# A cross attention written out in time slots: spread, layer norm, last split and value tiles in other slots, and five of thirteen key tiles scaled by ScalarE

## The chip, the cores and the metric

The kernel runs on one core of a Trainium2 chip. Its time is the device time of one execution in microseconds (us); three executions of the kernel before took 3275.10, 3276.64 and 3279.44 us (median 3276.64). PE is TensorE's matmul, PEld its weight load, DVE VectorE, ACT ScalarE, POOL GpSimd, SP the engine that issues all DMAs here.

## The reference

A decoder of six layers for 8 sequences of 256 rows and 256 channels; each layer is `x = layernorm(x + layer(x))`. The change lies in the second, cross attention to 1601 context rows per sequence, with 16 query heads of 128 channels that share 4 key and value heads:

```python
q = rmsnorm((x @ Wq + bq) by head, qn_w)
k = rmsnorm((ctx @ Wk + bk) by head, kn_w)      # 4 heads, each used by 4 query heads
v = (ctx @ Wv + bv) by head
scores = q @ k.T / sqrt(128) + mask
probs = softmax(scores)                           # over 1601
out = (probs @ v) @ Wo
x = layernorm(x + out)                            # eps 1e-5
```

The other five layers (gated linear attention, experts, rotary attention, memory attention, routed experts) are the same before and after.

## The kernel before

`cross_stage` (from line 526) handles the sequences i = 0 to 7 one after the other and overlaps the end of each with the start of the next. Almost every matrix product is three f16 products of a high and a low half. The 256 rows by 16 heads make 32 "heads" n of 128 rows (two row halves by 16), and 16 pairs m of two heads. The context makes 13 tiles e of 128 rows (the last has 65), in four column chunks j of 512.

All engines run the same list of slots t. `base(i) = 24 + 144 i` is slot h = 0 of sequence i, so a sequence has 144 slots; tables such as `scores_at`, `probs_at`, `mix_at` (lines 616 to 649) say what is issued in which slot, and within one slot each engine has a fixed order of calls (for PE line 1008 on, for ACT 1133 on, for DVE 1320 on). An engine runs its own list in order and waits on semaphores. What matters here:

- Per head: `scores` (PE, L936) in four slots, the running maximum `maxima` (DVE, L1239, L1244), `exp` (ACT, L1096) in two pieces, `split` (POOL, L826 the high half, L828 the low half, of the first 1024 columns; SP turns both by DMA), and `turn_probs` (PE, L945), which transposes the remaining five tiles in two steps, j = 2 and j = 3, in slots 2 and 3 of the head's four. ACT (`probs_hi`, L1079) and DVE (`probs_lo`, L1219) read them out of PSUM.
- Per pair: `mix` (PE, L972), probabilities times values, in eight parts in slots 8 (m + 1) to 8 (m + 1) + 7; the sum of the exponentials is inverted (`reciprocals`, slot 8 m + 8), transposed with broadcast (`spread`, PE, L954, slot 8 m + 14, for the last pair 8 m + 10), copied (`spread_copy`, ACT), multiplied in (`divide`, DVE, L1263), cut in halves (`output_hi` ACT L1110, `output_lo` POOL L832) and multiplied by Wo (`output`, PE, L991).
- Transposes, spreads and value tiles take turns in two PSUM banks: each PE step waits until the step before the last in that order has been read (`bank_read`). The order is that of the slots. Scores, keys and queries take turns in three other banks.
- Keys of the next sequence: product (PE, L879) in slots h = 120 to 132, bias (`raw_rows`, DVE, L1178) and square (`squares`, ACT, L1088) one slot on, row sums (DVE, L1187) and `scaled` (POOL) two slots on, transposition (`turn`, PE, L912) four slots on. `scaled` is three POOL instructions: add epsilon (L803), power -1/2 of 128x4 numbers (L805), and the product of 128x512 (L810), into one of two buffers in turn. ACT and DVE cut the transposed keys in halves (L1041, L1196).
- Values of the next sequence: thirteen tiles in the slots -11, -10, ..., -4, -2, 0, 2, 4, 6 around its h = 0 (`V_SLOTS`, line 614); ACT L1067 and DVE L1211 read them.
- Layer norm: in slot 141 DVE adds the residual (L1269) into `z`, takes statistics (L1276, L1280) and adds epsilon (L1283); in slot 143 POOL takes the power (`norm_pool`, L200); in slot 1 of the next sequence DVE scales `z` (`normalised`, L1288, two instructions) and SP stores it. `z` is also the third buffer for the low halves that `split` makes.
- Start: PE is fed by weight loads; thirteen value tiles in slots 13 to 30, and in slot 14 `value_bias` (L1002), the value bias times Wo for all 16 heads, in one go.

## Time and profile before

| | |
|---|---|
| time, median of three | 3276.64 us |
| the profiled execution | 3275.05 us, span 3273.3 us, mean granted clock 0.960 |
| PE busy | 2894.6 us (88%) |
| DVE busy | 2269.9 us (69%) |
| POOL busy | 1863.6 us (57%) |
| ACT busy | 1805.4 us (55%) |
| DMA | 43.7% of 16 engines' span |
| the cross attention in it | from 151 us to about 2142 us |

The profile lists, by line of the kernel, how long instructions were busy and what ended the idle time ahead of them; "L945 <- DVE L1219" reads: line 945's instruction could start when DVE's instruction of line 1219 had finished. A matmul that follows another without a wait starts about 0.16 us before the end that the profile gives the one ahead. The granted clock is 1.0 at 2.4 GHz and 0.5 at 1.2 GHz.

### The profile page before, as it was taken

Reading aid. Unit: us, or ns where it says so; the run is one execution under the profiler, and the core shown is the slowest. Engines: PE = TensorE matmul, PEld = TensorE weight load, DVE = VectorE, ACT = ScalarE, POOL = GpSimd, SP = SyncE. Lnnn points to the kernel's source line nnn. Section 1 sums busy time; section 2 is a strip of 40 time slices with the busy share of each in tenths; the row PEclk is TensorE's granted clock in tenths of the full one; section 3 lists DMA queues with packets and bytes.
Section 4 is the critical chain, followed back from the end, with each engine's and each line's share of the span. In section 5 each row is a group of like instructions: output and inputs, shape, how many; then the busy total and the mean of one; then the engine's idle time right before and its main releaser. Section 6 shows DMA issues by size and latency. Waiting matters only on the chain. (4 is left out here: it accounts for less than half of the span.)

```text
span 3273.3 us, 65076 instructions
## 1 busy us (share of the span) xinstructions
PE 2894.6 (88%) x21844; PEld 2004.9 (61%) x21844; DVE 2269.9 (69%) x6618; ACT 1805.4 (55%) x4143; POOL 1863.6 (57%) x1755
## 2 busy tenths in 40 slices
PE   7679989989989989989989989959589899978989
PEld 6536656656656756656746646746266666655666
DVE  4567777777777777777777767636688888865656
ACT  5446546545545546546546545524277677755544
POOL 0057667667667767767667666600356555537720
PEclk9899999999999999999999999979799999998979
DMA  1226526526627527527627526510344444435520
GB/s 42 66 77 127 105 52 127 104 50 131 101 50 135 98 47 137 98 49 135 101 50 133 104 43 112 99 49 30 109 69 86 80 84 80 82 82 195 170 63 27
DMA packets 794454, 293.14 MB, mean 90 GB/s; under 512 B 721024, under 2 KB 768648, under 8 KB 793868
## 3 DMA queue, kind: packets, MB, share of 16 engines
q1 hardware_dynamic: 794126, 288.98, 43.7%
q8 instruction: 179, 2.93, 0.4%
q14 instruction: 149, 1.22, 0.1%
HBM read 100.13 MB, written 12.58 MB: 34 GB/s over the span
## 5 line engine op out<-in xcount | busy, mean ns | idle before, releaser
L972 PE MATMUL ps<-cross_pT_sb,cross_v_sb 128*128 128x256 f16 (+1 forms) x4992 | 708.8, 273 | 12.6 <-DVE cross_pT_sb L1219 11.4
L1096 ACT ACTIVATE cross_sc_sb<-cross_sc_sb,cross_nmx_sb 128x1024 f32<-128x1024 f32 (+1 forms) x512 | 493.9, 965 | 296.0 <-DVE cross_nmx_sb L1244 296.0
L972 PEld LDWEIGHTS ps<-cross_pT_sb,cross_v_sb 128*128 128x128 f16 (+1 forms) x4992 | 472.7, 98 | 127.8 <-DVE cross_pT_sb L1219 15.0
L826 POOL CAST cross_stage_sb<-cross_sc_sb 128x1024 f16<-128x1024 f32 x256 | 265.7, 1038 | 461.8 <-ACT cross_sc_sb L1096 461.6
L1239 DVE CUSTOM_DVE_ANT_0 cross_sc_sb<-ps,cross_mask_sb,cross_nm_sb 128x512 f32<-128x512 f32 (+1 forms) x768 | 453.5, 590 | 106.6 <-PE ps L936 104.9
L828 POOL TENSOR_TENSOR cross_stage_sb<-cross_sc_sb,cross_stage_sb 128x1024 f16<-128x1024 f32 x176 | 375.4, 2133 | 14.2
L1219 DVE TENSOR_TENSOR cross_pT_sb<-ps,cross_pT_sb 128x512 f16<-128x512 f32 (+1 forms) x512 | 249.5, 487 | 158.1 <-ACT cross_pT_sb L1079 151.2
L936 PE MATMUL ps<-cross_kT_hi_sb,cross_qT_hi_sb 128*128 128x512 f16 (+1 forms) x1024 | 343.2, 335 | 7.4 <-DVE cross_nm_sb L1239 7.4
L936 PE MATMUL ps<-cross_kT_lo_sb,cross_qT_hi_sb 128*128 128x512 f16 (+1 forms) x1024 | 343.4, 335 | 0.0
L936 PE MATMUL ps<-cross_kT_hi_sb,cross_qT_lo_sb 128*128 128x512 f16 (+1 forms) x1024 | 340.9, 334 | 0.0
L1079 ACT CAST cross_pT_sb<-ps 128x512 f16<-128x512 f32 (+1 forms) x512 | 213.5, 417 | 183.2 <-PE ps L945 182.0
L2460 ACT ACTIVATE rotary_sc_sb<-rotary_sc_sb,rotary_nm_sb 128x128 f32<-128x128 f32 (+1 forms) x512 | 228.0, 447 | 98.7 <-DVE rotary_nm_sb L2539 98.6
L945 PE MATMUL ps<-ident,cross_sc_sb 128*128 128x128 f32 (+1 forms) x1280 | 226.7, 275 | 60.0 <-DVE cross_pT_sb L1219 55.1
L945 PEld LDWEIGHTS ps<-ident,cross_sc_sb 128*128 128x128 f32 (+1 forms) x1280 | 159.6, 140 | 163.2 <-issue 117.6
L2265 POOL TENSOR_TENSOR rotary_rot_sb<-rotary_byc_sb,rotary_bys_sb 128x512 f32<-128x512 f32 x80 | 102.8, 1286 | 209.6 <-DVE rotary_bys_sb L2529 209.6
L1239 DVE CUSTOM_DVE_ANT_0 cross_sc_sb<-ps,cross_mask_sb 128x512 f32<-128x512 f32 x256 | 176.7, 690 | 50.0 <-PE ps L936 43.4
L805 POOL TENSOR_TENSOR cross_rr_sb<-cross_rr_sb,neg_half 128x4 f32<-128x4 f32 x168 | 173.8, 1034 | 14.0
L828 POOL TENSOR_TENSOR cross_z_sb<-cross_sc_sb,cross_stage_sb 128x1024 f16<-128x1024 f32 x80 | 170.7, 2133 | 6.5
L2381 PE MATMUL ps<-ident,rotary_sc_sb 128*128 128x128 f32 x768 | 136.7, 287 | 38.0 <-ACT rotary_sc_sb L2460 19.5
L2539 DVE CUSTOM_DVE_ANT_0 rotary_sc_sb<-ps,rotary_cm_sb 128x128 f32<-128x128 f32 (+1 forms) x512 | 161.1, 352 | 6.8 <-PE ps L2372 5.9
L936 PEld LDWEIGHTS ps<-cross_kT_hi_sb,cross_qT_lo_sb 128*128 128x128 f16 x1024 | 101.1, 99 | 92.0 <-issue 1.9
L2544 DVE SCALAR_TENSOR_TENSOR rotary_pT_lo_sb<-ps,rotary_pT_hi_sb 128x384 f16<-128x384 f32 x256 | 141.3, 552 | 19.3 <-ACT rotary_pT_hi_sb L2468 18.8
(416 smaller groups left out, 7445.2 us busy)
## 6 DMA issues: line engine op xcount, KB each, us to landing
cross_bq_sb<-x_bq SPq DMA_DIRECT2D x64, 256.0 KB, 3.7
memory_c_in_sb<-ctxT SPq DMA_DIRECT2D x8, 1601.0 KB, 7.6
cross_mask_sb<-mask SPq DMA_DIRECT2D x48, 256.0 KB, 3.0
memory_v_in_sb<-ctx SPq DMA_DIRECT2D x8, 1536.0 KB
cross_c_in_sb<-ctxT SPq DMA_DIRECT2D x21, 512.0 KB, 5.5
cross_pT_sb<-cross_stage_sb SPq DMA_TRANSPOSE x432, 3.2
rows<-gla_xo_sb SPq DMA_DIRECT2D x8, 256.0 KB, 2.1
cross_v_sb<-x_wq SPq DMA_DIRECT2D x4, 512.0 KB, 9.2
```

Of the source, the lines that this page charges most:

```text
L805: pool.tensor_tensor(rr[0:m, x % 4, :], rr[0:m, x % 4, :], k.neg_half[0:m, 0:NKV], ALU.pow)\
L826: pool.tensor_copy(hi, p).then_inc(split_hi, 1)
L828: pool.tensor_tensor(lo, p, hi, ALU.subtract).then_inc(split_lo, 1)
L936: last = pe.matmul(out[:, 0:w], qT[u % 2][q][:, (n % G) * P:(n % G + 1) * P], kT[kk][:, g, e0:e0 + w], start=q + kk == 0, stop=q == 1)
L945: last = pe.transpose(t_bank(x)[0:rows[e], (e % G) * P:(e % G + 1) * P], sc[n % 3][:, e * P:e * P + rows[e]], ident[:])
L972: last = pe.matmul(ps[:, OB[m % 2], 0:2 * P], v[vv][0:rows[e], e, g * HD:(g + 1) * HD], pT(m % 2, pp, e)[0:rows[e]].rearrange("p g s -> p ...
L1079: act.copy(pT_p[m % 2][0][0:r, G * j - DT:G * j - DT + ne, n % 2, :], t_bank(x)[0:r, 0:ne * P].rearrange("p (e s) -> p e s", e=ne)).then_i ...
L1096: act.activation(piece, piece, ACT.Exp, bias=nmx[:, n % 3:n % 3 + 1], scale=-1.0, accum_out=sums[:, n, part:part + 1]).then_inc(exp_done i ...
L1219: dve.tensor_tensor(lo, t_bank(x)[0:r, 0:ne * P].rearrange("p (e s) -> p e s", e=ne), hi, ALU.subtract)\
L1239: dve.tensor_tensor_reduce(sc[n % 3][:, e0:e0 + w], s_bank(x)[:, 0:w], mask[:, e0:e0 + w], -1.0, 3.0e38 if c == 0 else nm[:, n % 3, c - 1: ...
L2460: last = act.activation(part, part, ACT.Exp, bias=nm[:, m % 4, st:st + 1], scale=-1.0, accum_out=sums[:, n, st:st + 1])
L2539: dve.tensor_tensor_reduce(sc[m % 4][:, a:b], ps[:, SCB[m % 2], a:b], cm[:, a:b], -SCALE, 3.0e38, ALU.add, ALU.min, nm[:, m % 4, st:st + 1 ...
```

## The change

- `spread` is issued two slots earlier, 8 m + 12, for all pairs but the last.
- The split of the last head (n = 31) moves from slot 121 to 124.
- The value tiles get the slots -14, -12, -11, -10, -9, -7, -5, -3, -1, 1, 3, 5, 7; in the first sequence slots 11 to 23, in the order of the tiles.
- The third low-half buffer is memory of its own and no longer `z`; the waits that this sharing needed go.
- Layer norm of sequence i: the residual stays in slot 141; the statistics go to slot 8 of the next sequence (DVE); epsilon, the negated mean, the power and the product of both to slot 9 (POOL, `scales`, four instructions); the scaling to slot 13 (ACT, two ACTIVATE with scale and bias from memory), the store to slot 15. For the last sequence all of it stands in the last slot.
- Key tiles e = 3, 5, 7, 9, 11: POOL still makes the power, but the product is made by ACT one slot later, in four ACTIVATE of 128x128 with a scale from memory.
- `value_bias` is cut in eight pieces of two heads, in slots 5 to 12.

```diff
-    stage = s.sb("stage", [P, 5 * DT * P], F16)
+    stage = s.sb("stage", [P, 6 * DT * P], F16)
     stage_hi = [stage[:, DT * P * n:DT * P * (n + 1)] for n in range(3)]
-    stage_lo = [stage[:, DT * P * (3 + n):DT * P * (4 + n)] for n in range(2)] + \
-               [s.z[:].rearrange("p c s -> p (c s)").bitcast(F16)]
+    stage_lo = [stage[:, DT * P * (3 + n):DT * P * (4 + n)] for n in range(3)]
...
-    V_SLOTS = (-11, -10, -9, -8, -7, -6, -5, -4, -2, 0, 2, 4, 6)
+    V_SLOTS = (-14, -12, -11, -10, -9, -7, -5, -3, -1, 1, 3, 5, 7)
...
-            split_at[h + SLOTS * n - 3] = (i, n)
+            split_at[h + SLOTS * n - (3 if n < HEADS - 1 else 0)] = (i, n)
...
-            spread_at[h + 8 * m + (14 if last <= 0 else 10)] = (i, m)
+            spread_at[h + 8 * m + (12 if last <= 0 else 10)] = (i, m)
...
-            v_at[h + t] = (i, mix_tiles[w])
+            if i:
+                v_at[h + t] = (i, mix_tiles[w])
+            else:
+                v_at[w + 11] = (i, w)
         xturn_at[h - (52 if i else 26)] = i
...
     slots = range(FIRST, LAST)
...
+    by_act = lambda what: what[1] == "k" and what[2] % 2 == 1 and what[2] > 2
+    n_act, n_pool = {}, {}
+    for what in units:
+        (n_act if by_act(what) else n_pool)[what] = len(n_act if by_act(what) else n_pool) + 1
...
+    def wait_nrm(eng, what):
+        if by_act(what):
+            eng.wait_ge(nrm_act, n_act[what])
+        else:
+            eng.wait_ge(nrm_pool, n_pool[what])
...
-                if h == 1 and 1 <= i <= B:
-                    store(i - 1)
+                if h == 15 and 1 <= i or t == LAST - 1:
+                    store(B - 1 if t == LAST - 1 else i - 1)
...
+                if by_act(what):
+                    return
...
-                if i >= 1 and n == 2:
-                    pool.wait_ge(s.xo_stored, 16 * i)
...
+            def scales(i):
+                pool.wait_ge(mv_made, i + 1)
+                pool.tensor_scalar(s.ve[:], s.mv[:, :, 1], LN_EPS, None, ALU.add).then_inc(s.var_ready, 1)
+                pool.tensor_scalar(nmean[:], s.mv[:, :, 0], -1.0, None, ALU.mult).then_inc(nmean_ready, 1)
+                pool.wait_ge(s.var_ready, i + 1)
+                pool.tensor_tensor(s.rstd[:], s.ve[:], k.neg_half[:, 0:ST], ALU.pow).then_inc(s.rstd_ready, 1)
+                pool.wait_ge(s.rstd_ready, i + 1)
+                pool.wait_ge(nmean_ready, i + 1)
+                pool.tensor_tensor(shift[:], nmean[:], s.rstd[:], ALU.mult).then_inc(shift_ready, 1)
...
-                if h == PERIOD - 1 and 0 <= i < B:
-                    s.norm_pool(pool, i)
+                if h == 9 and i >= 1 or t == LAST - 1:
+                    scales(B - 1 if t == LAST - 1 else i - 1)
...
-            def value_bias():
+            def value_bias(x):
                 pe.wait_ge(bv_ready, 1)
-                for x in range(2):
-                    pe.wait_ge(w_loaded["o", x], 16)
-                    for h in range(NH // 2 * x, NH // 2 * (x + 1)):
-                        last = pe.matmul(ps[:, YB, 0:D], bv_b[:, h // G, :], wo_in[x][:, h % (NH // 2), :],
-                                         start=h == 0, stop=h == NH - 1)
-                last.then_inc(bias_ps, 1)
+                pe.wait_ge(w_loaded["o", x // 4], 16)
+                for h in range(2 * x, 2 * x + 2):
+                    last = pe.matmul(ps[:, YB, 0:D], bv_b[:, h // G, :], wo_in[x // 4][:, h % (NH // 2), :],
+                                     start=h == 0, stop=h == NH - 1)
+                if x == 7:
+                    last.then_inc(bias_ps, 1)
...
-                if t == 14:
-                    value_bias()
+                if 5 <= t < 13:
+                    value_bias(t - 5)
...
+            def scaled(what):
+                x = u_index[what]
+                act.wait_ge(rr_ready, x + 1)
+                act.wait_ge(t_ps, t_index["turn", units[x - 2]] + 1)
+                for g in range(NKV):
+                    last = act.activation(nrm[x % 2][:, g * HD:(g + 1) * HD], raw[raw_slot(what)][:, g * HD:(g + 1) * HD],
+                                          ACT.Copy, scale=rr[:, x % 4, g:g + 1])
+                last.then_inc(nrm_act, 1)
...
+            def normalised(i):
+                act.wait_ge(shift_ready, i + 1)
+                for st in range(ST):
+                    last = act.activation(s.z[:, st, :], s.z[:, st, :], ACT.Identity, scale=s.rstd[:, st:st + 1],
+                                          bias=shift[:, st:st + 1])
+                last.then_inc(s.xo_ready, 1)
...
+                if t - 1 in scaled_at and by_act(scaled_at[t - 1]):
+                    scaled(scaled_at[t - 1])
...
+                if h == 13 and i >= 1 or t == LAST - 1:
+                    normalised(B - 1 if t == LAST - 1 else i - 1)
...
-                dve.wait_ge(turned_lo_d[2], d_before(i + 1, 2))
+                if i >= 1:
+                    dve.wait_ge(s.xo_stored, 16 * i)
...
-                dve.wait_ge(mv_made, i + 1)
-                dve.tensor_scalar(s.ve[:], s.mv[:, :, 1], LN_EPS, None, ALU.add).then_inc(s.var_ready, 1)
-
-            def normalised(i):
-                dve.wait_ge(s.rstd_ready, i + 1)
-                for st in range(ST):
-                    last = dve.tensor_scalar(s.z[:, st, :], s.z[:, st, :], s.mv[:, st, 0:1], s.rstd[:, st:st + 1],
-                                             ALU.subtract, ALU.mult)
-                last.then_inc(s.xo_ready, 1)
...
-                if h == PERIOD - 3 and 0 <= i < B:
-                    residual(i)
-                    statistics(i)
-                if h == 1 and 1 <= i <= B:
-                    normalised(i - 1)
+                if t in residual_at:
+                    residual(residual_at[t])
+                if h == 8 and i >= 1 or t == LAST - 1:
+                    statistics(B - 1 if t == LAST - 1 else i - 1)
```

## Rows read from the trace of the kernel before

**Rows 1.** Waits of PE in the cross attention: engine, line, releaser, us in total, times, longest

```profile
PE ps L945 <- DVE cross_pT_sb L1219: 55.1, 73, 2.7
PE ps L912 <- POOL cross_xo_sb L810: 22.6, 28, 2.0
PE ps L912 <- POOL cross_nrm_sb L810: 20.5, 25, 2.0
```

**Rows 2.** Busy time by stretch: key tiles, then last key transpose to first mix

```profile
core 0: us, PE busy (x) PEld busy (x) DVE busy (x) ACT busy (x) POOL busy (x), PEclk, DMA share, GB/s
671.40:707.20 35.80, 31.39 (x202) 20.08 (x202) 24.24 (x41) 16.23 (x31) 28.92 (x38) 1.00 0.00 1
224.50:252.50 28.00, 24.88 (x132) 12.38 (x132) 20.93 (x54) 15.20 (x30) 11.77 (x9) 1.00 0.27 56
707.20:741.60 34.40, 28.89 (x139) 14.05 (x140) 26.19 (x62) 15.20 (x30) 13.13 (x11) 0.90 0.25 54
1440.10:1473.30 33.20, 27.54 (x139) 13.62 (x140) 26.03 (x62) 15.19 (x30) 13.13 (x11) 0.95 0.26 55
1683.80:1715.60 31.80, 26.03 (x138) 12.89 (x138) 25.96 (x62) 15.20 (x30) 13.14 (x11) 1.00 0.27 57
```

**Rows 3.** Busy time of the matmuls of one value tile

```profile
697.67:699.13 1.46, 1.46 (x6) 0.49 (x5) 1.00 0.02 6
```

**Rows 4.** Timeline of DVE, layer norm of sequence 1: start, us, engine, line

```profile
721.35 0.75 DVE L1276 BATCH_NORM_STATS2 cross_bn_sb<-cross_z_sb 128x6 f32<-128x256 f32 x2
722.14 0.25 DVE L1280 BATCH_NORM_AGGREGATE cross_mv_sb<-cross_bn_sb 128x2 f32<-128x6 f32 x2
722.42 1.01 DVE L1283 TENSOR_SCALAR cross_ve_sb<-cross_mv_sb 128x2 f32<-128x2 f32 x1
...
727.12 2.91 DVE L1288 TENSOR_SCALAR cross_z_sb<-cross_z_sb,cross_mv_sb,cross_rstd_sb 128x256 f32<-128x256 f32 x2
```

**Rows 5.** Timeline of POOL in the same stretch

```profile
726.64 1.04 POOL L826 CAST cross_stage_sb<-cross_sc_sb 128x1024 f16<-128x1024 f32 x1
727.76 2.13 POOL L828 TENSOR_TENSOR cross_stage_sb<-cross_sc_sb,cross_stage_sb 128x1024 f16<-128x1024 f32 x1
```

**Rows 6.** The same as rows 4, after the last sequence, with POOL idle

```profile
2140.95 0.73 DVE L1288 TENSOR_SCALAR cross_z_sb<-cross_z_sb,cross_mv_sb,cross_rstd_sb 128x256 f32<-128x256 f32 x2 [0.81 <-POOL cross_rstd_sb L200]
```

**Rows 7.** Timeline of PE: two waits after that layer norm

```profile
730.78 0.45 PE L945 MATMUL ps<-ident,cross_sc_sb 128*65 128x128 f32 x1 [2.73 <-DVE cross_pT_sb L1219]
...
741.57 0.50 PE L972 MATMUL ps<-cross_pT_sb,cross_v_sb 128*128 128x256 f16 x3 [1.43 <-DVE cross_pT_sb L1219]
```

**Rows 8.** Timelines of POOL and PE at the third and fourth key tile

```profile
675.49 1.04 POOL L810 TENSOR_TENSOR cross_nrm_sb<-cross_sc_sb,cross_rr_sb 128x512 f32<-128x512 f32 x1
676.61 0.23 POOL L803 TENSOR_SCALAR cross_rr_sb<-cross_msq_sb 128x4 f32<-128x4 f32 x1
676.92 1.03 POOL L805 TENSOR_TENSOR cross_rr_sb<-cross_rr_sb,neg_half 128x4 f32<-128x4 f32 x1
...
679.22 0.40 PE L954 MATMUL ps<-ident,cross_rsum_sb 128*128 128x128 f32 x2 [1.33 <-DVE cross_pT_sb L1219]
```

**Rows 9.** Timeline of all engines around the spread of one pair in mid sequence

```profile
588.16 0.37 ACT L1104 COPY cross_spread_sb<-ps 128x256 f32<-128x256 f32 x1
...
588.90 0.74 DVE L1239 CUSTOM_DVE_ANT_0 cross_sc_sb<-ps,cross_mask_sb,cross_nm_sb 128x512 f32<-128x512 f32 x1
...
589.13 0.29 PE L945 MATMUL ps<-ident,cross_sc_sb 128*65 128x128 f32 x1 [0.49 <-DVE cross_pT_sb L1219]
...
589.46 0.26 ACT L1079 CAST cross_pT_sb<-ps 65x128 f16<-65x128 f32 x1 [0.16 <-PE ps L945]
...
589.75 0.29 DVE L1219 TENSOR_TENSOR cross_pT_sb<-ps,cross_pT_sb 65x128 f16<-65x128 f32 x1
...
590.10 0.50 PE L972 MATMUL ps<-cross_pT_sb,cross_v_sb 128*128 128x256 f16 x3
```

**Rows 10.** Timeline of PE at the start: half of `value_bias`

```profile
215.48 3.62 PE L1002 MATMUL ps<-cross_pT_sb,cross_spread_sb 128*128 128x256 f32 x16
```

More of the change, by code:

```diff
@@ L647, in cross_stage @@
         for w, t in enumerate(V_SLOTS):
-            v_at[h + t] = (i, mix_tiles[w])
+            if i:
+                v_at[h + t] = (i, mix_tiles[w])
+            else:
+                v_at[w + 11] = (i, w)
         xturn_at[h - (52 if i else 26)] = i
+    residual_at = {base(i) + PERIOD - 3: i for i in range(B)}
     slots = range(FIRST, LAST)
@@ L679, in cross_stage @@
     d_before = lambda i, n: 16 * (i * len(range(n % 3, HEADS, 3)) + n // 3)
-    (s_ps, s_read, t_ps, t_act, t_dve, sq_ready, sum_made, ms_made, rr_ready, nrm_ready, nmx_ready, exp_head, exp_done,
+    (s_ps, s_read, t_ps, t_act, t_dve, sq_ready, sum_made, ms_made, rr_ready, nrm_pool, nrm_act, nmx_ready, exp_head, exp_done,
      split_hi, split_lo, rsum_half, rsum_ready, pv_ps, v_free, of_ready, oT_hi, oT_ready, y_ps, x_biased, ctx_hi,
      ctx_ready, first_hi, first_ready, w_hi, w_ready, bias_ps, vbias_ready, bv_ready, qk_ready, small_loaded, bq_loaded, c_loaded,
-     bn_made, mv_made) = (s.sem(n) for n in (
-        "s_ps", "s_read", "t_ps", "t_act", "t_dve", "sq_ready", "sum_made", "ms_made", "rr_ready", "nrm_ready",
+     bn_made, mv_made, nmean_ready, shift_ready) = (s.sem(n) for n in (
+        "s_ps", "s_read", "t_ps", "t_act", "t_dve", "sq_ready", "sum_made", "ms_made", "rr_ready", "nrm_pool", "nrm_act",
         "nmx_ready", "exp_head", "exp_done", "split_hi", "split_lo", "rsum_half", "rsum_ready", "pv_ps", "v_free",
         "of_ready", "oT_hi", "oT_ready", "y_ps", "x_biased", "ctx_hi", "ctx_ready", "first_hi", "first_ready", "w_hi",
-        "w_ready", "bias_ps", "vbias_ready", "bv_ready", "qk_ready", "small_loaded", "bq_loaded", "c_loaded", "bn_made", "mv_made"))
+        "w_ready", "bias_ps", "vbias_ready", "bv_ready", "qk_ready", "small_loaded", "bq_loaded", "c_loaded", "bn_made", "mv_made", "nmean_ready", "shift_ready"))
     turned_hi_d, turned_lo_d = ([s.sem(f"turned_{a}_d{n}") for n in range(3)] for a in ("hi", "lo"))
@@ L908, in turn @@
                 m = rows[what[2]] if what[1] == "k" else P
-                pe.wait_ge(nrm_ready, y + 1)
+                wait_nrm(pe, what)
                 bank_read(x)
@@ L1115, in context_hi @@
                 if c == 0:
-                    act.wait_ge(t_ps, t_index["v", (i - 1, mix_tiles[-1])] + 1)
+                    act.wait_ge(t_ps, max(t_index["v", (i - 1, e)] for e in range(ET)) + 1)
                 act.copy(ctx_p[0][:, :, e0:e0 + w], c_in[:, :, 0:w]).then_inc(ctx_hi, 1)
@@ L1173, in raw_rows @@
                 if raw_before[what]:
-                    dve.wait_ge(nrm_ready, raw_before[what])
+                    wait_nrm(dve, units[raw_before[what] - 1])
                     dve.wait_ge(sq_ready, raw_before[what])
@@ L1232, in maxima @@
                     elif n == 2:
-                        dve.wait_ge(nrm_ready, u_index[i, "k", ET - 1] + 1)
+                        wait_nrm(dve, (i, "k", ET - 1))
+                        wait_nrm(dve, (i, "k", ET - 2))
                 else:
```

5 lines of the change are left out of this document (3 added, 2 removed).

## The prediction

> **What bounds the kernel now.** Read three views in this order. First the page: PE is busy for 88% of the span, so only PE's idle time and its half clock can be won. Second the list of PE's waits in the cross attention [rows 1]: 55.1 us end with DVE's reading of a transposed bank (L1219), 43.1 us (22.6 + 20.5) with POOL's scaled keys (L810). The first has two parts: seven waits of 2.73 us, one per transition between sequences (19.1 us), and 66 waits in mid sequence that share 36.0 us, 0.55 us each, all at the j = 3 transpose behind a spread, as in [rows 9]. Third the busy time by stretch [rows 2]. A transition has two stretches: from the first to the last key transpose 35.80 us with 4.4 us idle, and from there to the first mix 34.4, 33.2 or 31.8 us (three, three and one of the seven, mean 33.5). The last three differ by the granted clock alone, 0.90, 0.95 and 1.00: a fall to 1.2 GHz after the waits costs 2.6 or 1.4 us, on average 1.7. The same stretch ahead of sequence 0, where no layer norm lies, takes 28.0 us.
>
> Why it is longer later is seen at DVE. Its scaling of z takes 2.91 us [rows 4], and ends at 730.03, just behind POOL's low split (727.76 + 2.13 = 729.89, [rows 5]); the same two instructions take 0.73 us when POOL is idle [rows 6]. Behind it the bank stays unread, PE waits 2.73 us and later 1.43 us [rows 7].
>
> **The change, step by step.** The sum is made against the profiled execution, 3275.05 us (span 3273.3 and 1.75 around it); the median shown is 1.6 us above it.
>
> *Last key transpose to first mix.* Take the stretch at full clock, 31.8 us with 26.0 busy [rows 2]. Two value tiles leave it (five instead of three are issued before the last key transpose); one is 1.46 us of six matmuls less the 0.16 overlap, 1.3 us [rows 3], so -2.6. The idle 5.8 us and the overlap lost at some seven waits (1.1) are work of DVE that is late: residual, statistics and scaling were 5.6 us in this stretch, and only the residual (0.7) stays. PE's own work is then 31.8 - 2.6 - 6.9 = 22.3 us. Two waits are new: the value tiles in slots 3 and 7 come right behind the j = 3 transpose and need the bank that j = 2 filled; I price each by the wait of the same kind in [rows 9], 0.65 with its overlap, 1.3 together. For latencies that show up once the large wait is gone I add 1.4. Sum 25.0, against 33.5: -8.5. Lower bound of the gain: the stretch without layer norm, 28.0 less 2.6, plus the output of the last pair (0.7) is 26.1, -7.4, and if DVE stays behind anyhow the gain is the 2.2 us of blocked scaling and the clock, -4. Upper bound 22.3, -11.2.
>
> *First to last key transpose.* 35.8 us with 4.4 idle and nine waits, so 5.8 with overlap. POOL spent 2.3 us per key tile (0.23 + 1.03 + 1.04, [rows 8]) and saves 1.04 on five tiles; the spread wait of 1.33 goes, since its bank is no longer the one just filled. But the last split, 1.04 + 2.13 us [rows 5], used to run before the first tile, when POOL was idle, and now stands in slot 124 between the third and fourth. POOL ends the third at 675.49 + 1.04 = 676.53 [rows 8], the split at 679.75, the power of the fourth (0.23 + 1.03 and gaps) at 681.1. ACT's four products: a 128-column read takes 0.26 [rows 9], no less than 1.04 for four, I take 1.1 (bounds 0.9 and 1.6): 682.3. PE, without the spread, stands there from about 679.3: a wait of 3.0. Everything behind the waiting ACT (squares of the sixth tile, the probabilities of the last head) is late by it, and so are DVE's sums, but POOL still works on the fifth tile meanwhile. Later units no longer wait: POOL has 1.3 and 2.3 us in turn against PE's 2.5 to 3 per slot. So 35.8 - 5.8 + 0.3 + 3.0 + 2.6 (the two value tiles) = 35.9. The 3.0 us wait is as long as the 2.73 that a fall of the clock followed in six of seven transitions, so I keep the 1.7 of that: 37.6, or +1.8. Bounds: 33 (the wait hides) and 41 (it is passed on to the next tiles).
>
> Both together -6.7, for seven transitions -46.9.
>
> *Spread two slots earlier, mid sequence.* The j = 3 transpose no longer waits for j = 2's bank. But what is late next is near. In [rows 9] DVE ends that read and goes on with a maximum (588.90, 0.74 us), then the j = 3 read (589.75, 0.29 us), and the mix at 590.10 waits for that one. The maximum starts when the read ends, as before; only ACT's j = 3 copy (589.46, 0.26 us), which held DVE up, comes earlier, since the 0.37 us spread copy is out of ACT's way. DVE's read then starts with the end of the maximum, at 589.56: 0.19 us gained. In pairs where the maximum waits for PE's scores nothing is gained. I take 0.19 for the 66 waits: -12.5. Bounds: 0 (the spread's own 0.22 us is paid elsewhere) and the whole 36.0.
>
> *Statistics in slot 8, scaling in slot 13.* DVE's 0.75 + 0.25 us [rows 4] fall where it has gaps: nothing. POOL's four small instructions come behind a split and the bias; ACT then stands in slot 13 until about 8.9 us after the first mix and works on two ACTIVATE of 256 columns (0.37 us each for the copy in [rows 9], with operands from memory I take 1.1 together). The probabilities' copy of slot 14 is queued behind, and DVE's read and the second pair's mix wait for it: +0.7 each time, +4.9 (bounds 0 and 15).
>
> *Start.* `value_bias`, 32 matmuls in two groups of 3.62 us [rows 10], stood alone in PE; its pieces now stand in slots 5 to 12, where PE waits for keys in nearly every slot. -7 (bounds 0 and -10, as the value tiles of slots 11 and 12 also fill waits).
>
> *End.* Two more small POOL instructions (0.23 each) and 1.1 on ACT for 0.73 on DVE [rows 6]: +0.8. The buffer of its own, the dropped waits and the five slots less cost and bring nothing: nobody waited there.
>
> Sum: -46.9 - 12.5 + 4.9 - 7.0 + 0.8 = -60.7. 3275.05 - 60.7 = 3214.3, and 1.6 for the median: **3216 us**.
>
> **Two rules of the Trainium skill beside it.** The row shows DVE's scaling ending with POOL's low split [rows 4, 5]. The Trainium skill (SBUF — State Buffer, section "SBUF: two separate sides") says that VectorE and GpSimd share one pair of ports as an exclusive lock, while ScalarE never waits for anyone. By that, ACT's scaling cannot be held up by a split, and the +4.9 stands; were ACT held as DVE was, by 2.2 us, it would be +20. The second speaks against the change: a 128-column copy took ACT 0.26 us [rows 9]. The Trainium skill (ScalarE: Activation LUTs, "What ACT_TABLE_LOAD costs") gives an ACTIVATE 186 ns and 0.833 ns per column, 93 ns more for an operand from memory, 93 ns of overlap: an estimate of 1.27 us for the four, more than POOL's single 1.04. By it the sum would be 1.2 us smaller in gain.
>
> **The rivals.**
> - *The mid-sequence waits go in full*: 66 x 0.55 = 36.0 instead of 12.5. For it: PE is the busiest engine. Against: the mix stands 1 us behind on the same DVE chain [rows 9]. 3192 us.
> - *DVE stays the bound of the transitions*: it is busy 26 of 31.8 us [rows 2]; 21 remain for a stretch of 25, and it works in order. The two stretches then bring 3 instead of 6.7: 7 x 3.7 = +26, 3242 us.
> - *Slower: the keys become a loop over three engines.* ACT waits for POOL's power; the square of the key tile two further on is queued behind it on ACT, its sum on DVE behind that, and POOL's next power behind the sum. If nothing overlaps, two tiles take 2.4 + 1.4 (POOL), 1.1 + 0.6 (ACT), 0.7 (DVE) and the transposed halves 1.2, 7.4 us against PE's 5.2: 2.2 more for each of five, 11 per transition, +77: 3293 us. It decides from 8.7 us per transition. Against it: POOL works on the even tile while ACT works on the odd one.
>
> **How the numbers follow.** Forecast 65%, mid-sequence waits in full 13%, DVE the bound 15%, loop 7%. The range, 3172 to 3250, takes in the first three with their bounds. This kernel's measurement can tell 0.2% (6.5 us) from no change: faster 0.91 (all but the loop and a small rest), same 0.02, slower 0.07.
>
> **What would show it.** Right: in the stretch to the first mix no wait of PE above 1 us, and about 25 us; a wait of about 3 us on the key transpose behind the last split, with ACT's new scaling as the releaser; the half clock, if any, behind that wait; in mid sequence the j = 3 waits gone and the mix (L972) waiting 0.4 to 0.6 us instead. Wrong: first to last key transpose above 41 us, or a transition in which ACT (L1088, L1041) is late throughout.

## The result, and the profile after

The changed kernel takes **3287.38 us** (median of 20 runs, 3275.57 to 3295.95); beside it the kernel before took 3276.44 us (20 runs, 3270.06 to 3281.52). The ratio is 1.0032, 95% interval 1.0023 to 1.0040: slower by 0.3%, where 3216 us had been forecast. The time lies outside the range of 3172 to 3250.

The profiled execution after took 3281.41 us, 6.4 us more than the one before. The page of the changed kernel shows little difference in busy time, and the two groups of matmuls that the spread edit touches:

```profile
span 3279.7 us, 65220 instructions
PE 2881.0 (88%) x21844; PEld 2016.0 (61%) x21844; DVE 2262.7 (69%) x6594; ACT 1857.4 (57%) x4319; POOL 1823.2 (56%) x1739
...
L996 PE MATMUL ps<-cross_pT_sb,cross_v_sb 128*128 128x256 f16 (+1 forms) x4992 | 713.0, 274 | 52.7 <-DVE cross_pT_sb L1263 52.7
...
L969 PE MATMUL ps<-ident,cross_sc_sb 128*128 128x128 f32 (+1 forms) x1280 | 223.8, 273 | 9.2 <-DVE cross_v_sb L1255 8.6
```

The 55.1 us of waits of the transposed probabilities [rows 1] are 9.2 now (L969), and the mix (L996, L972 before) waits 52.7 instead. In the list of PE's waits after, PE waits for ACT's new products (L1120) where it had waited for POOL's (L810 before), and for more: 53.2 us (27.4 + 25.8) in 35 waits against 43.1 in 53 [rows 1]. The fourth line below is new: L903 is the line of all products of a tile, and these are value tiles that wait for a bank with probabilities in it.

```profile
PE ps L996 <- DVE cross_pT_sb L1263: 52.7, 114, 2.4
PE ps L936 <- ACT cross_xo_sb L1120: 27.4, 17, 3.8
PE ps L936 <- ACT cross_nrm_sb L1120: 25.8, 18, 3.0
PE ps L903 <- DVE cross_pT_sb L1263: 13.6, 14, 1.0
```

The busy time by stretch of one transition after (the fourth of the seven), in three stretches: first to last key transpose; from there to the first mix; from there to the second pair's mix. They answer to [rows 2], and the tables of this kind further down have the same columns:

```profile
core 0: us, PE busy (x) PEld busy (x) DVE busy (x) ACT busy (x) POOL busy (x), PEclk, DMA share, GB/s
1163.10:1206.10 43.00, 35.65 (x213) 22.04 (x213) 24.98 (x42) 22.63 (x53) 26.81 (x35) 0.96 0.10 13
1206.10:1233.20 27.10, 23.31 (x127) 11.59 (x128) 19.44 (x51) 13.53 (x28) 12.44 (x10) 1.00 0.32 60
1233.20:1245.70 12.50, 11.11 (x85) 7.79 (x82) 9.71 (x32) 7.95 (x17) 8.67 (x9) 1.00 0.80 145
```

The second stretch is shorter than the 33.5 us of before, as it should be, at full clock. The first went from 35.8 to 43.0, of which 2.6 are the value tiles that moved into it (213 matmuls for 202). Means over the seven transitions, each read between the same instructions:

| us per transition | before | after | forecast |
|---|---|---|---|
| first to last key transpose | 35.8 | 43.5 | 37.6 |
| last key transpose to first mix | 33.5 | 27.3 | 25.0 |
| first to second pair's mix | 11.4 | 12.6 | 12.1 |
| sum | 80.7 | 83.3 | 74.7 |

Seven transitions thus cost 18 us instead of bringing 42. Between the second pair's mix and the next first key transpose a sequence takes 161.8 us instead of 163.1, so the middle brings 10 us. In the profiled pair the first key transpose of sequence 0 comes 3.8 us later than before, and what lies behind the last mix takes 3.4 us less. Both stretches differ by some microseconds between any two profiles here, of the same code too, so that nothing is read from them.

All of PE's waits in that transition, from the first to the last key transpose (a "unit" is a key tile on its way to its transposition, counted from 0):

```profile
1163.07 0.66 PE L936 MATMUL ps<-ident,cross_nrm_sb 128*128 128x128 f32 x4 [0.87 <-POOL cross_nrm_sb L826]
1174.22 0.66 PE L936 MATMUL ps<-ident,cross_xo_sb 128*128 128x128 f32 x4 [2.95 <-ACT cross_xo_sb L1120]
1185.79 0.38 PE L903 MATMUL ps<-cross_wv_hi_sb,cross_ctx_hi_sb 128*128 128x512 f16 x1 [0.95 <-DVE cross_kT_lo_sb L1240]
1189.40 0.66 PE L936 MATMUL ps<-ident,cross_xo_sb 128*128 128x128 f32 x4 [0.86 <-ACT cross_xo_sb L1120]
1196.25 0.66 PE L936 MATMUL ps<-ident,cross_xo_sb 128*128 128x128 f32 x4 [0.55 <-ACT cross_xo_sb L1120]
1203.42 0.65 PE L936 MATMUL ps<-ident,cross_xo_sb 128*128 128x128 f32 x4 [1.85 <-ACT cross_xo_sb L1120]
```

After the first line, which stands in the kernel before too, there are three kinds of wait: unit 3, the fourth (2.95 us), a value tile in slot 130 (0.95), and the units 7, 9 and 11 that ACT scales (0.86, 0.55, 1.85). Each kind stands at another edit. So the experiments take the edits back one at a time and together.

### The profile page after: what moved, and what is told of

The parts are those of the page before. It is cut to its first block and busy times, and to the rows that moved or that the text cites. A ratio compares the mean times of both kernels' runs of the same rounds, so it can differ in the third digit from the quotient of the medians.

```text
span 3279.7 us, 65220 instructions
## 1 busy us (share of the span) xinstructions
PE 2881.0 (88%) x21844; PEld 2016.0 (61%) x21844; DVE 2262.7 (69%) x6594; ACT 1857.4 (57%) x4319; POOL 1823.2 (56%) x1739
## 3 DMA queue, kind: packets, MB, share of 16 engines
q1 hardware_dynamic: 794126, 288.98, 43.1%
## 5 line engine op out<-in xcount | busy, mean ns | idle before, releaser
L996 PE MATMUL ps<-cross_pT_sb,cross_v_sb 128*128 128x256 f16 (+1 forms) x4992 | 713.0, 274 | 52.7 <-DVE cross_pT_sb L1263 52.7
L996 PEld LDWEIGHTS ps<-cross_pT_sb,cross_v_sb 128*128 128x128 f16 (+1 forms) x4992 | 472.5, 98 | 182.4 <-DVE cross_pT_sb L1263 66.7
L842 POOL TENSOR_TENSOR cross_stage_sb<-cross_sc_sb,cross_stage_sb 128x1024 f16<-128x1024 f32 x256 | 546.0, 2133 | 20.7
L969 PE MATMUL ps<-ident,cross_sc_sb 128*128 128x128 f32 (+1 forms) x1280 | 223.8, 273 | 9.2 <-DVE cross_v_sb L1255 8.6
L969 PEld LDWEIGHTS ps<-ident,cross_sc_sb 128*128 128x128 f32 (+1 forms) x1280 | 159.7, 140 | 76.9 <-issue 18.7
L2504 ACT ACTIVATE rotary_pT_hi_sb<-ps 128x384 f16<-128x384 f32 x256 | 121.7, 475 | 51.1 <-PE ps L2417 50.1
```

Source lines behind the costliest of these rows:

```text
L842: pool.tensor_tensor(lo, p, hi, ALU.subtract).then_inc(split_lo, 1)
L969: last = pe.transpose(t_bank(x)[0:rows[e], (e % G) * P:(e % G + 1) * P], sc[n % 3][:, e * P:e * P + rows[e]], ident[:])
L996: last = pe.matmul(ps[:, OB[m % 2], 0:2 * P], v[vv][0:rows[e], e, g * HD:(g + 1) * HD], pT(m % 2, pp, e)[0:rows[e]].rearrange("p g s -> p ...
```

## Experiments

All are the changed kernel with edits undone, unless said otherwise; each has its time and its ratio to the kernel before on the same chip, with a 95% interval. Three groups of runs were made on three chips: the four of the first section (the kernel before took 3276.10 us there), those of the second (3276.23) and those of the third (3274.30). A difference of two times within a section is good to 3 or 4 us; across sections, and to the changed kernel, it can be off by 5 us and more, and the stretches in the traces, which repeat to 0.1 us where the clock doesn't fall, are the better witness. "Clean" is the kernel with three edits undone: split, ACT's share and value tiles.

The expectations weigh three causes: S, the split at slot 124 and the wait behind it; A, ACT's share of the products, which queues behind ACT's other work; V, the value tiles in the slots between two keys.

### One edit undone at a time

**The last split back at slot 121.**

```
-            split_at[h + SLOTS * n - (3 if n < HEADS - 1 else 0)] = (i, n)
+            split_at[h + SLOTS * n - 3] = (i, n)
```

> The changed kernel with one edit undone: the split of the last head is back at slot 121 (three slots before the end), ACT's share of the units and the moved value tiles stay. Measured so far: first to last key transpose went from 35.8 us to about 43.5 per transition; 2.6 of the 7.7 are two value tiles more in that stretch, 5.1 are waits. Theory S (the split at slot 124): PE's wait of 2.95 us on the fourth key transpose goes, and with it the clock fall behind it (1.7), so 4.7 of the 5.1 come back in each of seven transitions: stretch 38.8, time 3287 - 33 = 3254 us. Rival A (scaling in ACT's queue): the later waits stay and the work that the early wait covered queues up later: stretch 42 to 43.5, time 3277 to 3287 us. Rival V (value tiles): stretch unchanged, 3287 us.

Measured 3263.12 us, 0.9963 [0.9952, 0.9975], 24 us under the changed kernel. The key stretch is 40.4 us in all seven, 3.1 less, not 4.7: the wait goes, but others that it had covered come back (0.55, 0.19 and 1.09 us at units 3, 4 and 5).

**Every unit scaled by POOL.**

```
-    by_act = lambda what: what[1] == "k" and what[2] % 2 == 1 and what[2] > 2
+    by_act = lambda what: False
```

> The changed kernel with all thirteen key units and all query units scaled by GpSimd, none by ACT; the split stays at slot 124. Theory S: the wait on the fourth key transpose stays, as GpSimd still finishes the split before it comes to that unit, and is longer by the product there (1.5 instead of 1.3 us): time 3287 to 3290 us. Rival A (the ACT products stand behind the value evictions in ACT's order, and those behind TensorE's value tiles, so each ACT unit starts 1.3 to 3.5 us late): without them the later waits (0.55 to 1.85 us on units 7, 9 and 11) go, at least 3 us per transition: stretch 40.5, time 3266 us or less. Rival V: 3287 us.

Measured 3276.61 us, 1.0001 [0.9991, 1.0012], 11 us under the changed kernel. ACT's share costs time; it doesn't save any. Some 4 us of the 11 are in the first sequence, whose key stretch goes from 46.3 to 42.7 us; a transition goes only from 83.3 to 82.8 us.

**The value tiles back.**

```
-    V_SLOTS = (-14, -12, -11, -10, -9, -7, -5, -3, -1, 1, 3, 5, 7)
+    V_SLOTS = (-11, -10, -9, -8, -7, -6, -5, -4, -2, 0, 2, 4, 6)
```

> The changed kernel with the value tiles of the second to eighth sequence back in their old slots (the first one at -11 instead of -14); split and ACT's share as changed. Theory S and rival A: the stretch from first to last key transpose loses two value tiles, which go to the stretch behind it, 2.6 us in, 2.6 us out; waits stay: 3287 us, within 4 us. Rival V (a value tile in slots 130 and 132 takes the banks and ACT's and DVE's time between two key transposes, and the whole loop goes longer): the 5.1 us of waits per transition go, 3287 - 36 = 3251 us.

Measured 3256.12 us, 0.9939 [0.9923, 0.9956]: 31 us, the most of the three, though S and A had expected nothing of it. Only rival V had put a size like it (36). A transition takes 79.6 instead of 83.3 us: the key stretch gives 4.5 (43.5 to 39.0), of which the next one takes 1.5 back (27.3 to 28.8) with the two tiles, and 0.8 leave the stretch between the first mixes.

**Split and POOL together.**

> The changed kernel with both undone: split of the last head at slot 121 and every unit scaled by GpSimd; value tiles, layer norm, spread and the start stay as changed. Theory S: as with the split alone, 3254 us (the products are off the path). Rival A: as with GpSimd alone or better, 3266 us or less. If the two add up: 5.1 us of seven transitions, 3287 - 36 = 3251 us or a little less. Rival V: 3287 us. GpSimd would be the bound again only if its 13 units (3.2 us each, 41.6 us) no longer fit in the stretch, which would show as waits of TensorE for GpSimd's product on units 6 to 12.

Measured 3257.90 us, 0.995 [0.9934, 0.9966]. Theory S's 3254 is near, but nothing in S or A explains the 31 us of the value tiles, and V's 3287 fell here. No single cause survives. A transition takes 80.5 us, as with the split alone undone: beside the moved value tiles, and with the split at 121, ACT's share costs a transition nothing that shows.

### Do the three add up?

**All three undone ("clean").** Left are the layer norm's move with the buffer of its own, the spread and the new start.

> The changed kernel with split, ACT's share and value tiles all undone: left are the layer norm in slots 8 to 13, the spread two slots earlier and the new start. From key transpose 0 to the second mix a transition took 80.7 us before, 83.3 changed, 80.5 with the split undone, 79.6 with the value tiles undone, 80.35 with split and ACT's share undone. If the three edits' costs add up (theory now: the split's wait, and the bank waits of the value tiles at slots 130, 147 and 151, 0.95 to 0.97 us each, are two separate causes): 80.35 - 3.7 = 76.6 us, so 7 x 3.7 = 26 us under the 3258 of the last one: 3232 us. Rival (both act through the same loop of TensorE, ACT, DVE and GpSimd, so that the second undone brings little): 79.6 us, 3253 us or more.

Measured **3227.69 us**, 0.9849 [0.9827, 0.987]: 60 us under the changed kernel, where the three single steps sum to 66; the rival's 3253 fell. It beats both kernels. Its three stretches:

```profile
1139.70:1175.60 35.90, 31.61 (x202) 20.07 (x202) 24.48 (x41) 16.22 (x31) 28.95 (x38) 1.00 0.00 1
1175.60:1203.60 28.00, 25.57 (x139) 12.99 (x139) 21.41 (x55) 15.09 (x30) 12.43 (x10) 1.00 0.29 56
1203.60:1215.30 11.70, 11.12 (x81) 7.80 (x81) 9.07 (x31) 7.32 (x16) 8.56 (x9) 1.00 0.70 162
```

The key stretch is that of before to a tenth [rows 2]; the second is at the 28.0 us of the stretch without layer norm. The sum is 75.6 us against 80.7. In none of the seven transitions does the granted clock fall. One more thing is in the key stretch: the spread's wait of 1.33 us [rows 8] has gone from it, and it is no shorter, as waits at units 3 and 4 (0.30 and 0.48) and a longer one at unit 5 (0.91 for 0.58) stand there instead. With the spread alone back at slot 14 (the run after the next) the key stretch is 35.8 us too.

**Split and value tiles undone, ACT's share kept.**

> The changed kernel with split and value tiles undone, the five units still scaled by ACT. If ACT's share costs only what the runs so far showed with the split at 121 (0.15 us in the key stretch of later sequences, 3.6 us in the first sequence's): 5 us over the kernel with all three undone, 3237 us. Rival A (ACT's products behind value evictions): with value tiles not yet in slots 130 and 132 the products no longer queue behind them, so ACT's share relieves GpSimd and the time is under that of the kernel with all three undone: 3225 us or less.

Measured 3235.35 us, 0.987 [0.9852, 0.9888], so 7.7 us over the clean kernel, and the slowest clean run is faster than the fastest of these; the rival's 3225 fell. The two stretches of a transition, 36.4 and 28.8 us, are 1.3 us longer together than those of the clean kernel:

```profile
1146.90:1183.30 36.40, 31.46 (x202) 20.13 (x202) 23.66 (x40) 21.55 (x51) 23.65 (x33) 1.00 0.00 1
1183.30:1212.10 28.80, 25.57 (x138) 12.99 (x138) 21.55 (x55) 15.57 (x31) 12.42 (x10) 1.00 0.28 55
```

POOL is busy 23.65 instead of 28.95 us, so 5.3 us of work have left it, and the stretch got longer. POOL's timeline ahead of unit 11 shows that it wasn't short of time:

```profile
1177.76 0.23 POOL L817 TENSOR_SCALAR cross_rr_sb<-cross_msq_sb 128x4 f32<-128x4 f32 x1 [2.17 <-DVE cross_msq_sb L1231]
1178.07 1.04 POOL L819 TENSOR_TENSOR cross_rr_sb<-cross_rr_sb,neg_half 128x4 f32<-128x4 f32 x1
```

POOL had been idle for 2.17 us and waited for DVE's row sums. The power ends at 1179.11. ACT's four products run from 1179.29 for 1.26 us, and PE starts at 1180.61, having waited 1.85 us:

```profile
1180.61 0.66 PE L936 MATMUL ps<-ident,cross_xo_sb 128*128 128x128 f32 x4 [1.85 <-ACT cross_xo_sb L1120]
```

In the clean kernel PE waits 1.05 us for the same unit, released by POOL. The kernel before has that wait too, and there too POOL had waited for DVE's row sums, 1.19 us:

```profile
1189.44 0.23 POOL L803 TENSOR_SCALAR cross_rr_sb<-cross_msq_sb 128x4 f32<-128x4 f32 x1 [1.19 <-DVE cross_msq_sb L1187]
1191.96 0.66 PE L912 MATMUL ps<-ident,cross_xo_sb 128*128 128x128 f32 x4 [1.05 <-POOL cross_xo_sb L810]
```

What such a unit waits for is the length of the chain of key product, bias, square, sum, power and scaling, not POOL's time. It isn't so of every unit: in that transition of the kernel before POOL had idled 1.48, 0.57, 1.19 and 1.04 us ahead of units 0, 8, 11 and 12, but had worked without a pause ahead of units 5 and 10, at which PE waits 0.58 and 0.25 us.

**The spread back at slot 14,** on the clean kernel.

```
-            spread_at[h + 8 * m + (12 if last <= 0 else 10)] = (i, m)
+            spread_at[h + 8 * m + (14 if last <= 0 else 10)] = (i, m)
```

> As the kernel with all three undone, with the spread of the row sums also back at its old slot (14 after the pair's start): left are the layer norm and the start. Theory: the spread edit is worth what the changed kernel's trace shows between the second and the last mixes, 1.3 us a sequence, 10 us in all: 3242 us where the kernel with the spread at 12 has 3232. Rival (the wait only moves from the transposes of the probabilities to the mix and the gain comes from elsewhere): the same time, 3232 us.

Measured 3237.26 us, 0.9877 [0.9859, 0.9896]: the spread's slot is worth 9.6 us.

**Layer norm not moved.** The kernel before with only the spread and the start changed.

```
+            spread_at[h + 8 * m + (12 if last <= 0 else 10)] = (i, m)
...
+            if i:
+                v_at[h + t] = (i, mix_tiles[w])
+            else:
+                v_at[w + 11] = (i, w)
...
+                if 5 <= t < 13:
+                    value_bias(t - 5)
```

> The kernel before with only the spread's slot and the start (value bias in eight pieces, the first sequence's value tiles in order from slot 11) changed; layer norm, split, scaling and value tiles of the transitions as before. Theory: the layer norm's move is what shortens the stretch behind the last key transpose, so here the transitions stay at 80.7 us; 10 us come from the spread and about 1 from the start: 3265 us, and the kernel with all three undone is 7 x (80.7 - 76.6) = 29 us faster. Rival (most of that stretch's gain came with the other edits): 3240 us or less.

Measured 3259.91 us, 0.9942 [0.9922, 0.9962]. Against the clean kernel the layer norm's move, with its buffer, is worth 32.2 us, 4.6 per transition. And of the 16.3 us that this kernel has won over before, 9.6 are the spread's by the run above, which leaves 6.7 for the start. That is a difference of differences; in the traces sequence 0, from its first key transpose to its second pair's mix, goes from 85.5 to 80.7 us, so 4.8. The stretches of the fourth transition sum to 80.5 us:

```profile
1154.20:1190.00 35.80, 31.57 (x201) 20.09 (x201) 24.42 (x41) 16.20 (x31) 28.84 (x38) 1.00 0.00 1
1190.00:1223.30 33.30, 27.61 (x139) 13.39 (x139) 26.02 (x62) 15.19 (x30) 13.12 (x11) 0.95 0.32 56
1223.30:1234.70 11.40, 11.12 (x81) 7.81 (x81) 8.34 (x27) 6.60 (x14) 6.91 (x5) 1.00 0.71 163
```

### One edit redone at a time, on the clean kernel

**The split at 124 alone.**

> The kernel with all three undone (3228 us) with the last split alone put at slot 124 again. Theory S: TensorE waits 2.9 us for the fourth key unit, its clock falls behind the wait, and the stretch grows by about what split and value tiles together showed with ACT's share in (39.0 against 36.4, 2.6 us): 7 x 2.6 = 18 us, 3246 us. Rival (without the value tiles in slots 130 and 132 the waits of key units 8 to 12, 2.5 us in that stretch, take the delay up): 3232 us or less.

Measured 3247.05 us, 0.9917 [0.9902, 0.9931], 19.4 over clean. The rival fell. POOL's and PE's timelines in the fourth transition:

```profile
1150.09 1.04 POOL L840 CAST cross_stage_sb<-cross_sc_sb 128x1024 f16<-128x1024 f32 x1
1151.21 2.13 POOL L842 TENSOR_TENSOR cross_stage_sb<-cross_sc_sb,cross_stage_sb 128x1024 f16<-128x1024 f32 x1
...
1154.85 1.04 POOL L826 TENSOR_TENSOR cross_xo_sb<-cross_raw_sb,cross_rr_sb 128x512 f32<-128x512 f32 x1
...
1155.95 1.11 PE L936 MATMUL ps<-ident,cross_xo_sb 128*128 128x128 f32 x4 [2.76 <-POOL cross_xo_sb L826]
```

The four transposes behind the wait already take 1.11 us, not 0.66: PE is at 1.2 GHz. Two transitions of this kernel by stretch, the first without and the second with a fall:

```profile
425.60:463.50 37.90, 31.60 (x202) 20.09 (x202) 24.50 (x42) 16.23 (x31) 32.03 (x40) 1.00 0.07 14
1145.00:1184.40 39.40, 34.27 (x201) 21.56 (x201) 23.92 (x41) 16.34 (x31) 32.05 (x40) 0.91 0.12 14
```

Over 35.9 the split costs 2.0 us at full clock and up to 3.5 with a fall, 2.4 in the mean. The wait of 2.76 us itself isn't the price: the waits of units 3 and 4 (0.30 and 0.48 us in the clean kernel) are contained in it, and 2.76 less these is the 2.0. Where the clock falls, the 0.91 us of unit 5 goes too, under PE's slower work.

**The last five value tiles at odd slots.**

```
+    V_SLOTS = (-11, -10, -9, -8, -7, -6, -5, -4, -1, 1, 3, 5, 7)
```

> The kernel with all three undone, with the last five value tiles of the second to eighth sequence one slot later (-1, 1, 3, 5, 7 for -2, 0, 2, 4, 6), so that each stands in the slot of a single transpose of the probabilities' last piece. Theory (bank waits): that one transpose's bank and the value tile's are the same pair, and the value tile waits for the bank that the three-tile piece ahead of it had (0.97 us each at 147 and 151 in the changed kernel): stretch behind the last key transpose 28.0 + 2 or a little more, 7 x 2.4 = 17 us, 3245 us. Rival (only the two value tiles moved into the key stretch cost): 3228 us.

Measured 3239.43 us, 0.9899 [0.9882, 0.9916], 11.7 over clean (of another chip): the rival fell, the theory was 5 us too high. PE's timeline in slots 147 to 151:

```profile
1200.79 0.30 PE L969 MATMUL ps<-ident,cross_sc_sb 128*65 128x128 f32 x1 [0.61 <-DVE cross_v_sb L1255]
1202.06 0.38 PE L903 MATMUL ps<-cross_wv_hi_sb,cross_ctx_hi_sb 128*128 128x512 f16 x1 [0.97 <-DVE cross_pT_sb L1263]
...
1209.81 0.38 PE L903 MATMUL ps<-cross_wv_hi_sb,cross_ctx_hi_sb 128*128 128x512 f16 x1 [0.97 <-DVE cross_pT_sb L1263]
```

With two banks in turn, piece j = 2, piece j = 3 and a value tile in consecutive steps make the third wait for the first: 0.97 us, twice, and their neighbours wait 0.61, 0.33 and 0.34. Of these 3.2 us, 1.25 show up in the stretch, since 2.1 us of waits of the clean kernel there are gone in exchange (0.73, and 1.41 at the first mix); another 0.8 comes up to the second pair's mix. A transition is 2.0 us longer.

**The first eight value tiles earlier.**

```
+    V_SLOTS = (-14, -12, -11, -10, -9, -7, -5, -3, -2, 0, 2, 4, 6)
```

> The counterpart: the first eight value tiles at the changed kernel's slots (-14 to -3, two of them ahead of the last key transposes), the last five at -2, 0, 2, 4, 6. Theory: the value tile in slot 130 stands behind a key transpose and a spread, waits 0.95 us for its bank, and what it takes of ACT's time keeps the next key units waiting: key stretch 35.9 + 2.6 (the two tiles' own time, which the stretch behind gives back) + 1.0 to 1.8; in all 7 x 1.0 to 1.8 = 7 to 13 us, 3238 us. Rival (the odd slots are the whole cost): 3228 us.

Measured 3238.25 us, 0.9887 [0.9872, 0.9903], 10.6 over clean, as expected. Two stretches, then PE's waits in the first of them:

```profile
1149.30:1189.60 40.30, 34.18 (x213) 21.35 (x213) 25.78 (x43) 17.50 (x33) 28.95 (x38) 1.00 0.00 1
1189.60:1215.10 25.50, 23.18 (x126) 11.55 (x126) 19.93 (x53) 13.78 (x28) 12.43 (x10) 1.00 0.30 61
```
```profile
1169.26 0.38 PE L903 MATMUL ps<-cross_wv_hi_sb,cross_ctx_hi_sb 128*128 128x512 f16 x1 [0.95 <-DVE cross_kT_lo_sb L1240]
...
1175.29 0.66 PE L936 MATMUL ps<-ident,cross_nrm_sb 128*128 128x128 f32 x4 [0.88 <-POOL cross_nrm_sb L826]
```

The first stretch takes 4.4 us more, the second gives 2.5 back. The key stretch still has its waits, although 2.6 us of PE's own work were put between the keys. The rows of the other engines show how the value tile in slot 130 gets there:

```profile
1171.39 0.69 DVE L1255 SCALAR_TENSOR_TENSOR cross_v_sb<-ps,cross_v_sb 128x512 f16<-128x512 f32 x1 [2.27 <-ACT cross_v_sb L1091]
1171.99 0.68 DVE L1231 TENSOR_REDUCE cross_msq_sb<-cross_sq_sb 128x4 f32<-128x512 f32 x1
1172.76 0.23 POOL L817 TENSOR_SCALAR cross_rr_sb<-cross_msq_sb 128x4 f32<-128x4 f32 x1 [3.54 <-DVE cross_msq_sb L1231]
```

PE's product of the value tile waits 0.95 us for its bank, ACT's reading waits for PE, and DVE stands idle for 2.27 us until ACT has read. The row sum of unit 8, whose product PE had made two slots earlier, is the next entry of DVE's list, so POOL gets it after 3.54 idle us, and PE waits 0.88 us for unit 8 instead of 0.32.

**ACT's products ahead in their slot,** with split and value tiles undone.

```
                 if t in kturn_at:
                     turned(kturn_at[t])
+                if t - 1 in scaled_at and by_act(scaled_at[t - 1]):
+                    scaled(scaled_at[t - 1])
                 if t in spread_at:
```

> The kernel with split and value tiles undone and five units scaled by ACT (3235 us), with ACT's products issued right behind its own eviction of the key tiles, ahead of the spread's copy, the value eviction and the output's first half in their slot. Theory A (ACT's share costs because it queues behind those evictions: waits of 0.70, 0.40 and 1.85 us of TensorE on units 7, 9 and 11, and 0.97 us for a bank behind unit 12): 1.3 us come back in each of seven transitions, and 5 in the first sequence: 3221 to 3226 us. Rival (the chain itself is longer: GpSimd's add and power, then four products of 1.28 us on ACT instead of 1.04 on GpSimd): 3235 us, or more if the evictions behind the products now hold a bank longer.

Measured 3243.37 us, 0.9908 [0.9894, 0.9922]: 8 us over the kernel with the products behind the evictions (of another chip). The theory of the queue fell: it had 1.3 us per transition come back, and a transition takes 76.9 us for 77.0. Unit 11 waits 1.71 instead of 1.85 us, but the value tile behind it is now read after ACT's products, the row sum of unit 12 stands behind that reading in DVE's list, and unit 12 waits 1.57 us. So the key stretch is 37.5 instead of 36.4 us, and the stretch to the first mix 27.7 instead of 28.8. That is the rival's second clause, with the loss given back one stretch later. Sequence 0 is 4 us longer; the rest of the 8 us lies, in the profiled pair, ahead of its first key transpose (2.6) and behind the last mix (1.2).

### The account

| edit, on the clean kernel | per transition, us | time, us |
|---|---|---|
| split at 124 | +2.4 | +19.4 |
| value tiles at odd slots | +2.0 | +11.7 |
| value tiles into slots 130, 132 | +1.9 | +10.6 |
| five units by ACT | +1.3, and 3.6 in the first sequence | +7.7 |
| together | 75.6 + 7.6 = 83.2 (measured 83.3) | 49.4 (measured 59.7) |

Per transition the four costs add up to the changed kernel within 0.1 us. That is closer than they deserve, as they aren't independent, and two deviations cancel. The two halves of the value tiles' move cost 2.0 and 1.9 us on the clean kernel, but 4.8 together (80.5 us with split and POOL undone, against 75.6), 0.6 of it a fall of the clock in three of the seven transitions. ACT's share costs 1.3 us on the clean kernel, but beside the moved value tiles 0.6 (83.3 against 82.8) or, with the split at 121, nothing. So in the changed kernel itself the value tiles cost more, and ACT's share less, than the table has.

The times of the last column add up less well, by 10 us, and most of that is the comparison across chips: by the ratios to the kernel before on the same chip the four are 0.68, 0.50, 0.38 and 0.21%, in all 1.77% or 58 us, and the changed kernel lies 1.83% or 60 us above the clean one. For ACT's share the two profiles have 12.5 us at the first part of the last pair's mix (2096.20 against 2083.69 us) and 8.1 in the span, since what lies behind the stage differed by 4 us between two profiles of the same code there.

## Why the prediction was wrong, point by point

- **First to last key transpose: +1.8 forecast, +7.7 measured. This is the step that failed** (above 41 us was the sign named for it), and in it the sentence "Later units no longer wait". I took the nine waits of the stretch (5.8 us with overlap) to be POOL's throughput, 2.3 us per unit against PE's slot, and let them vanish with the products that leave POOL. For the most part they are the latency of a key's way through PE, DVE, ACT, DVE and POOL: POOL itself idled ahead of four of the six units that PE waits for in the kernel before, by 0.57 to 1.48 us, and 2.17 us ahead of unit 11 with its products on ACT. The rows on POOL that I had read [rows 8] were of tiles without such a pause. Moving five products to ACT gave POOL 5.3 us back and made the stretch 0.5 us longer; that is 6.0 us from the forecast -5.5 (5.8 less 0.3 kept), as much as the whole miss of 5.9. Part of that term was the spread's wait of 1.33 us, and it brought nothing either: the key stretch is 35.9 us with the spread at 12 and 35.8 with it at 14. The two others nearly cancel: the split 2.4 for 3.0 + 1.7, the value tiles 4.4 for 2.6. The stretch has also fewer waits than I had counted: six hold its 4.4 idle us, not nine, so 5.8 with overlap should have been 5.4.
- **The wait behind the split**: forecast 3.0 us, released by ACT's product; measured 2.95, released by L1120. The fall of the clock behind it: in six of seven transitions of the changed kernel. But its net price on the clean kernel is 2.4, as it covers two or three later waits.
- **Value tiles**: priced at PE's own time. In the key stretch DVE's and ACT's reading of them stands in those engines' lists ahead of the keys' sums and squares, and makes the 2.6 us of the two tiles 4.4; the next stretch gives 2.5 back.
- **To the first mix: 25.0 forecast, 27.3 measured.** With the tiles at -2, 0, 2, 4, 6 it is 25.5. The odd slots' bank waits were seen, and priced at 0.65 each; they are 0.97, and each delays the transpose next to it too. The layer norm's part of the term was 5.9 and measured 5.5 (33.5 to 28.0).
- **Statistics and scaling in slots 8 and 13**: +0.7 forecast, +0.33 in the clean kernel (11.43 to 11.76); of the +1.1 in the changed kernel 0.8 come from the odd slots.
- **Middle of the sequences**: 12.5 forecast, 9.6 by run and 10.6 by trace. The next thing late was the one named. One of the waits after, on the mix: 

```profile
592.47 0.50 PE L996 MATMUL ps<-cross_pT_sb,cross_v_sb 128*128 128x256 f16 x3 [0.41 <-DVE cross_pT_sb L1263]
```

- **Start**: 7 forecast, 6.7 by the runs and 4.8 by the traces. In the changed kernel it doesn't show, since ACT's share costs about 4 us in the first sequence's keys.
- **The rivals**: "the keys become a loop over three engines", at 7%, had the right sign and its 3293 us are near, but the mechanism is mostly another: ACT's share is 1.3 of the 7.6 us per transition, and 0.6 or less beside the moved value tiles. The other 6.3 belong to edits that no rival named as costs. Its price of 11 us per transition is far off; that the time came near 3293 is luck. The chances had their fault there: four additions to one stretch that was already waiting, and one sum in which all of them were cheap.
- **The two rules of the Trainium skill.** The row of the changed kernel shows ACT's scaling of z, 1.09 us, while POOL's high split runs (1242.70, 1.04 us); DVE had needed 2.91 [rows 4] beside the high and low split. Behind the last sequence, where POOL is idle, ACT's scaling takes 1.09 us as well (at 2151.33). That agrees with the Trainium skill (SBUF — State Buffer, section "SBUF: two separate sides"), by which ScalarE never waits for that lock.

```profile
1242.54 1.09 ACT L1148 ACTIVATE cross_z_sb<-cross_z_sb,cross_shift_sb,cross_rstd_sb 128x256 f32<-128x256 f32 x2
```

  ACT's four products took 1.28 us where I had taken 1.1:

```profile
1171.82 1.04 POOL L819 TENSOR_TENSOR cross_rr_sb<-cross_rr_sb,neg_half 128x4 f32<-128x4 f32 x1
1172.89 1.28 ACT L1120 ACTIVATE cross_xo_sb<-cross_raw_sb,cross_rr_sb 128x128 f32<-128x128 f32 x4 [2.29 <-POOL cross_rr_sb L819]
```

  The estimate from the Trainium skill (ScalarE: Activation LUTs, "What ACT_TABLE_LOAD costs") had been 1.27 us.

## What to carry to other kernels

A wait that names an engine says who came last, not that this engine lacks time: look at that engine's own idle time ahead of the instruction, and if it waited too, the stretch is paced by a chain's latency, which a second engine for one link lengthened here. In such a stretch inserted work wasn't hidden: what other engines do for it stood in their lists ahead of the chain. With banks in turn a step put right behind two others waited for the first of them, and its neighbours waited too; place it by the order of the banks, not by where a slot looks empty. When a change bundles several edits, forecast each with its own sign: here two were worth 42 us together, one 5 to 7, and three others took it all back. And measure costs also in pairs: that single steps sum to the whole doesn't show that they are independent.

## What the runs showed of the hardware

- TensorE's clock fell to 1.2 GHz (0.91 and 0.96 granted in two stretches) behind waits of 2.76 and 2.95 us; in the clean kernel, whose longest wait in a transition is 1.41 us, it stayed at 2.4 GHz in all seven transitions. In the kernel with the split alone at 124 the same wait was followed by a fall in five transitions of seven, for 0.2 to 1.6 us more. A wait of that length isn't needed for a fall: with the split back at 121, where no wait in a transition is longer than 1.85 us, the clock fell in two transitions of seven, in the stretch to the first mix (0.94 granted, 1.6 us more each). What tells these transitions from the others stays open.
- DVE's scaling took 2.91 us beside POOL's split and 0.73 without [rows 4 to 6]; ACT's took 1.09 us beside POOL's high split and without, its sixteen instructions 584 to 602 ns each. Taking the layer norm out of that stretch was worth 32 us over seven transitions, twice the 7 x 2.2 us of the stretching itself, since the waits and the fall of the clock behind it went as well.
